# Softmax of a graph kernel with single scans and a split score load; message pass with twelve buffers and flags on another queue

## What was changed

The softmax does each long scan once: a scan forward, then one backward over its result, and the pieces' ends are exchanged for both sides at once; their effect is added with masks (`lead`, `trail`) and two combined operations. The division is replaced by a logarithm, a difference and a second exponential; differences and ScalarE's functions go in four chunks. Folding and transposing become one matmul per column (`edge_major_pe`), which the first pass uses as well. Scores are loaded in four parts, three of them during the score pass, in which the masks are built too. The message pass has a ring of 12 message buffers in place of 4, loads five ahead, the first five during the softmax, and its flags are loaded from GpSimd's queue.

```diff
-        def fold_pe(pe, src, rowt, n):
-            ...
-        def fold_act(a, rowt, n, scale=1.0):
-            ...
+        def edge_major_pe(pe, src, w, ready):
+            for j in range(2 * TB):
+                if j in ready:
+                    pe.wait_ge(kinds_up, ready[j])
+                b, c = divmod(j, CPB)
+                last = pe.matmul(ps[4 + j // TB][:, (j % TB) * PCS:(j % TB + 1) * PCS], src[:, 512 * b + c:512 * (b + 1):CPB],
+                                 w[:, :], start=True, stop=True)
+            last.then_inc(edge_major, 1)
...
+        def load_messages(sp, i, u):
+            gated(sp, scaled, through(scaled, i, u + 1 - BODY))
+            sp.dma_start(G2[:, u % BODY], msg2[i * BODY + u]).then_inc(messages_in[u % BODY], 16)
...
+                @block.gpsimd
+                def _(g):
+                    def body(i, u, left):
+                        gated(g, scanned, through(scanned, i, u + 1 - FLAGS))
+                        g.dma_start(hold[:, u % FLAGS, :], hold2[i * BODY + u].unsqueeze(1).to_broadcast([2, D, BLK])
+                                    ).then_inc(hold_in[u % FLAGS], 16)
+                    pair_blocks(g, body)
                 @block.sync
                 def _(sp):
                     def body(i, u, left):
-                        b = i * BODY + u
-                        gated(sp, scanned, through(scanned, i, u + 1 - FLAGS))
-                        sp.dma_start(hold[:, u % FLAGS, :], hold2[b].unsqueeze(1).to_broadcast([2, D, BLK])
-                                     ).then_inc(flag_in[u % FLAGS], 16)
-                        gated(sp, scaled, through(scaled, i, u - 3))
-                        sp.dma_start(G2[:, u % 4], msg2[b]).then_inc(messages_in[u % 4], 16)
+                        if left >= AHEAD:
+                            load_messages(sp, i, u + AHEAD)
...
+        def load_scores(n):
+            def load(sp):
+                (_, p0), (turn, p1) = parts[n - 1:n + 1]
+                if turn:
+                    for j, s in enumerate(stored):
+                        sp.wait_ge(s, sent[s.num] + 16 * (p1 * BPP // 4))
+                for r in range(4):
+                    sp.dma_start(PA[r * PCS + p0:r * PCS + p1, 0:PL], score_d[r].rearrange("(i f) -> i f", i=PCS)[p0:p1, :]
+                                 ).then_inc(s_in, 16)
+            return load
+        sweep("score", tab8_d, idx8_d, side={
+            "vector": {1: piece_caps, 3: lead_mask, 5: trail_mask, 7: piece_flag_rows},
+            "tensor": {4: piece_flags_pe}, "sync": {7: load_scores(1), 12: load_scores(2)},
+            "sync_end": load_scores(3)})
...
-                scan_pieces(v, b_, capp, small[0:PQ, 7, 0:1], a_, ALU.min, ALU.max, -BIG, False)
-                L.step(v, v.tensor_tensor(b_, b_, last_of_run[:, :], ALU.mult))
-                scan_pieces(v, c_, same_next, small[0:PQ, 6, 1:2], b_, ALU.mult, ALU.add, 0.0, True)
-                L.step(v, v.tensor_tensor(a_, a_, c_, ALU.subtract))
-                ...
-                L.step(v, v.reciprocal(b_, c_))
-                L.step(v, v.tensor_tensor(a_, a_, b_, ALU.mult))
+                L.step(v, v.tensor_tensor_scan(c_, cap_prev, a_, -BIG, ALU.min, ALU.max))
+                L.step(v, v.tensor_tensor_scan(c_[:, back], cap_next[:, back], c_[:, back], -BIG, ALU.min, ALU.max))
+                across(1, c_, cap_rows, -BIG, ALU.min, ALU.max)
+                L.step(v, v.scalar_tensor_tensor(c_, cap_lead, scol[:, 2:3], c_, ALU.min, ALU.max))
+                v.wait_ge(trail_up, 2)
+                L.step(v, v.scalar_tensor_tensor(c_, cap_trail, scol[:, 3:4], c_, ALU.min, ALU.max))
+                for j in range(CH):
+                    L.step(v, v.tensor_tensor(chunk(a_, j), chunk(a_, j), chunk(c_, j), ALU.subtract))
+                    v.sem_inc(exp_req, 1)
+                v.wait_ge(exp_done, CH)
+                L.step(v, v.tensor_tensor_scan(c_, same_prev[:, :], b_, 0.0, ALU.mult, ALU.add))
+                L.step(v, v.tensor_tensor(c_, c_, last_of_run[:, :], ALU.mult))
+                L.step(v, v.tensor_tensor_scan(b_[:, back], same_next[:, back], c_[:, back], 0.0, ALU.mult, ALU.add))
+                across(2, b_, all_rows, 0.0, ALU.mult, ALU.add)
+                L.step(v, v.scalar_tensor_tensor(b_, lead, scol[:, 2:3], b_, ALU.mult, ALU.add))
+                for j in range(CH):
+                    L.step(v, v.scalar_tensor_tensor(chunk(b_, j), chunk(trail, j), scol[:, 3:4], chunk(b_, j), ALU.mult, ALU.add))
+                    v.sem_inc(ln_req, 1)
+                for j in range(CH):
+                    v.wait_ge(ln_done, j + 1)
+                    L.step(v, v.tensor_tensor(chunk(a_, j), chunk(a_, j), chunk(b_, j), ALU.subtract))
+                    v.sem_inc(exp_req, 1)
```

More of the change, by code:

```diff
@@ L57 @@
 HALF = NBP // 2
+AHEAD = HALF % BODY
 EPS = 1e-5
@@ L114, in build @@
         xn = sb("xn", [NP, NK, D])
[L115 to L118, removed]
+        node_tiles = sb("node_tiles", [128, 3, NK, D])
+        hn, rn, gn = (node_tiles[0:NP, j] for j in range(3))
+        gn128 = node_tiles[:, 2]
         small = sb("small", [128, 8, 32])
@@ L121, in build @@
         fold = sb("fold", [PQ, PCS])
+        mean_fold = sb("mean_fold", [PQ, PCS])
         srow = sb("srow", [1, 3, PQ + 1])
@@ L129, in build @@
         scal = sb("scal", [128, NB * CPB])
-        G2 = G[:, :, :, :].rearrange("p r c w -> p (r c w)")[:, 0:4 * CPB * 2 * D].rearrange(
-            "p (s h c f) -> p s h c f", s=4, c=CPB, h=2)
+        G2 = G[:, :, :, :].rearrange("p r c w -> p (r c w)")[:, 0:BODY * CPB * 2 * D].rearrange(
+            "p (s h c f) -> p s h c f", s=BODY, c=CPB, h=2)
         GS2 = GS[:, :, :, :].rearrange("p s c (h f) -> p s c h f", h=2)
@@ L222, in carry_pe @@
             pe.matmul(ps[3][0:PQ, 0:1], init, ones[0:1, 0:1], start=True, stop=True).then_inc(carry_col, 1)
-        kinds_up = sem("kinds_up"); folded = sem("folded"); fold_out = sem("fold_out"); edge_major = sem("edge_major")
-        FC = PL // 512
+        kinds_up = sem("kinds_up"); edge_major = sem("edge_major")
         TB = BPP * CPB // 2
-        def fold_pe(pe, src, rowt, n):
[L230 to L236, removed]
+        def edge_major_pe(pe, src, w, ready):
             for j in range(2 * TB):
+                if j in ready:
+                    pe.wait_ge(kinds_up, ready[j])
                 b, c = divmod(j, CPB)
-                last = pe.transpose(ps[4 + j // TB][:, (j % TB) * PCS:(j % TB + 1) * PCS],
-                                    rowt[:, 512 * b + c:512 * (b + 1):CPB], ident[0:PCS, 0:PCS])
+                last = pe.matmul(ps[4 + j // TB][:, (j % TB) * PCS:(j % TB + 1) * PCS], src[:, 512 * b + c:512 * (b + 1):CPB],
+                                 w[:, :], start=True, stop=True)
             last.then_inc(edge_major, 1)
-        def fold_act(a, rowt, n, scale=1.0):
-            for j in range(FC):
-                a.wait_ge(folded, (n - 1) * FC + j + 1)
-                a.activation(rowt[:, 512 * j:512 * (j + 1)], ps[2 + j % 2][0:PCS, :], ACT.Copy, scale=scale).then_inc(fold_out, 1)
         def edge_major_out(v, dst, n):
@@ L429, in build @@
             "sync": {1: load_types, 4: store_indices, 7: exchange_ends, 9: load_kinds},
-            "scalar": {t: zero_fill(t) for t in range(1, TURNS)} | {
-                14: lambda a: (zero_fill(14)(a), fold_act(a, PA[0:PCS, 0:PL], 1))},
+            "scalar": {t: zero_fill(t) for t in range(1, TURNS)},
             "gpsimd": {1: node_numbers, 4: gather_rows},
             "tensor": {10: lambda pe: carry_pe(pe, 1, False), 12: lambda pe: carry_pe(pe, 2, True),
-                       14: lambda pe: fold_pe(pe, pc, PA[0:PCS, 0:PL], 1)},
+                       14: lambda pe: edge_major_pe(pe, pc, fold, {0: 1})},
             "vector": {2: count_rows, 6: find_ends, 8: lambda v: (index_runs(v), piece_flags(v)), 10: count_kinds,
@@ L570, in build @@
         flag_in = [sem(f"flag_in{j}") for j in range(FLAGS)]
+        hold_in = [sem(f"hold_in{j}") for j in range(FLAGS)]
         gathered = [sem(f"gathered{j}") for j in range(RING)]
@@ L574, in build @@
         msg_out = [sem(f"msg_out{j}") for j in range(RING)]
-        messages_in = [sem(f"messages_in{j}") for j in range(4)]
+        messages_in = [sem(f"messages_in{j}") for j in range(BODY)]
         turned_ = sem("turned_blocks")
@@ L586, in build @@
         progress = (turned_, scaled, scanned, heldt, held_up, joined, relued, mixed, backt, copied)
-        sent.update({s.num: 0 for s in (*idx_in, *flag_in, *gathered, *spread_in, *stored, *msg_out, *messages_in, *progress)})
+        sent.update({s.num: 0 for s in (*idx_in, *flag_in, *hold_in, *gathered, *spread_in, *stored, *msg_out, *messages_in, *progress)})
         def through(s, i, off):
@@ L666, in _ @@
                     all_blocks(sp, body, side.get("sync"))
+                    if "sync_end" in side:
+                        side["sync_end"](sp)
                     for j, s in enumerate(stored):
```

(134 more changed lines are left out.)

## What the kernel has to compute

```python
# third layer, per edge e = (src, dst), for 4 active rules
scores = (score_base[:, None] + score_rule) * scale           # [edges, 4]
m = segment_max(scores, dst); e = exp(scores - m[dst])
d = segment_sum(e, dst);      attn = e / d[dst]               # softmax over each node's edges
mean_attn = attn.mean(axis=1)
msg = (x_src @ W_r[edge_type])                                # [edges, 64]
out = segment_sum(msg * mean_attn[:, None], dst) + bias
...                                                           # layer norm, relu, residual; fourth layer
```

## The kernel as it stood

| What | us |
|---|---|
| time, median of 3 | 7324.41 |
| profiled execution: time / span | 7328.07 / 7326.3 |
| busy: TensorE / VectorE / ScalarE / GpSimd | 3536.2 / 2807.7 / 788.5 / 4867.5 |
| message pass, transposes before the scan (mean of 404) | 0.427 |
| message pass, transposes after the scan (mean of 404) | 0.430 |
| message pass, issue of the first message load on SyncE's queue | 0.47 |
| message pass, VectorE idle on message loads (5850 to 6150, 73 waits) | 157.9 |

### Profiler output for the unedited kernel

How to read it: one execution, slowest core, us unless ns; L and a number is a source line. 1 busy time by engine, 2 the same in 40 slices (tenths; PEclk the granted TensorE clock), 3 DMA queues, 4 the chain that set the end, 5 groups by cost and what they waited for, 6 DMA issues and landing times. The chain is left out here.

```text
span 7326.3 us, 71622 instructions
## 1 busy us (share of the span) xinstructions
PE 3536.2 (48%) x12764; PEld 1841.2 (25%) x12764; DVE 2807.7 (38%) x3210; ACT 788.5 (11%) x1748; POOL 4867.5 (66%) x5081
## 2 busy tenths in 40 slices
PE   2233243333334333334333334777774354799997
PEld 1111122222222222222222222222221233333332
DVE  3324422222222333332333332444445545566665
ACT  0000011000001000001000001111110011122221
POOL 5777776777775777776777773777773001777776
PEclk9999975555555555555555555555555555555555
DMA  4443332222222222222222223444442254344443
GB/s 107 92 127 94 94 94 51 66 66 66 66 65 56 66 66 66 66 66 63 66 66 66 66 66 94 126 128 128 128 127 74 85 159 126 95 110 110 110 111 88
DMA packets 781749, 653.53 MB, mean 89 GB/s; under 512 B 324944, under 2 KB 691691, under 8 KB 777553
## 3 DMA queue, kind: packets, MB, share of 16 engines
q0 software_dynamic: 163568, 194.15, 13.7%
q1 hardware_dynamic: 332533, 237.12, 11.9%
q10 hardware_dynamic: 285556, 221.26, 9.2%
HBM read 405.14 MB, written 246.81 MB: 89 GB/s over the span
## 5 line engine op out<-in xcount | busy, mean ns | idle before, releaser
L684 POOL DMA_INDIRECT G<-tab_d,idx x4848 | 4636.7, 956 | 1669.8 <-issue 1513.1
L708 PE MATMUL ps<-ident,G 128*64 128x128 f32 (+1 forms) x3232 | 838.5, 415 | 1760.2 <-issue 1131.2
L794 DVE TENSOR_TENSOR_SCAN run<-hold,run,ps 64x512 f32<-64x512 bf16 x808 | 1025.4, 1269 | 1505.7 <-PE ps L708 1490.6
L708 PE MATMUL ps<-ident,GS 128*64 128x128 f32 x1616 | 417.3, 413 | 1285.1 <-DVE GS L772 1285.1
L708 PEld LDWEIGHTS ps<-ident,G 128*64 128x64 f32 (+1 forms) x3232 | 445.9, 162 | 2303.4 <-issue 2246.3
L835 ACT ACTIVATE O<-ps 128x256 f32<-128x256 f32 x1010 | 386.9, 383 | 4539.9 <-PE ps L715 4525.2
L715 PE MATMUL ps<-ident,run 64*128 64x64 f32 x4040 | 742.3, 336 | 100.0 <-DVE run L794 72.3
L772 DVE TENSOR_TENSOR GS<-G,scal 128x256 f32<-128x256 f32 x404 | 172.3, 426 | 1420.4 <-DMA G<-tab_d,idx 1420.4
L715 PEld LDWEIGHTS ps<-ident,run 64*128 64x128 f32 x4040 | 566.3, 214 | 505.7 <-issue 503.6
L477 POOL DMA_INDIRECT gn<-scan_d,end_idx x150 | 149.9, 999 | 691.6 <-POOLq L886 594.9
L708 PEld LDWEIGHTS ps<-ident,GS 128*64 128x64 f32 x1616 | 216.1, 158 | 1380.4 <-issue 1350.8
(11 more groups left out here) (223 smaller groups left out, 1516.8 us busy)
## 6 DMA issues: line engine op xcount, KB each, us to landing
scan_d<-O ACTq DMA_DIRECT2D x1010, 128.0 KB
G<-tab_d,idx POOLq DMA_INDIRECT x4848
hold<-hold_d SPq DMA_DIRECT2D x1010, 64.0 KB
EX<-spread_d SPq DMA_DIRECT2D x404, 152.0 KB
spread_d<-PC ACTq DMA_DIRECT2D x28, 1152.0 KB
msg_d<-G ACTq DMA_DIRECT2D x202, 128.0 KB, 2.3
G<-msg_d SPq DMA_DIRECT2D x101, 256.0 KB, 9.7
scan_d<-O ACTq DMA_DIRECT2D x101, 256.0 KB
```

Source lines behind the costliest of these rows:

```text
L684: g.indirect_dma_start(G[:, u, c, 0:width], None, table, bass.IndirectOffsetOnAxis(ap=idx[:, u // GRP, q:q + 1], axis=0)).then_inc(gathere ...
L708: last = pe.transpose(ps[u % 2][0:W, c:BLK:CPB], src[:, c, cc], ident[:, :])
L794: v.tensor_tensor_scan(run[0:D, u % 2, :], flag, val, run[0:D, (u + 1) % 2, BLK - 1:BLK], *ops).then_inc(scanned, 1)
```

## Measured

Faster: a run takes 3.2% less time than it did.

The kernel takes 7088.03 us (median of 4, 7086.73 to 7088.98) where the kernel before takes 7324.6; the ratio is 0.9679, with a 95% interval from 0.9662 to 0.9696. The forecast was 7109 us. The total came out close, but the three stretches behind it did not: from the first and last instructions of the two traces,

The account below looks back on a forecast made before the run. The prediction held that nothing runs beside the softmax or the message pass, so their savings are the kernel's, with SyncE's full queue setting the message pass: 7324 - 80 - 135 = 7109 us, range 7065 to 7180.

Parts of the forecast that it names:

- the three terms of its sum: Whole kernel: softmax saves about 80 us, message pass about 135 us, side work in the score pass counts nothing.
- Message pass: Message pass: without flags on SyncE's queue, a block falls from about 4.1 to 2.8 us, saving about 135 us.
- 384 KB in 4.1 us: Message pass: SyncE's queue read as full, moving 384 KB per 4.1 us; 256 KB at that rate takes 2.7 us.
- 2.8 us a step without the flags: Message pass: 2.8 us for each of 101 blocks, five prefetched, with some contention from a third queue.
- Softmax: Between score and message pass: some 166 us become about 85, by fewer long scans and no reciprocal; saves about 80 us.
- Matmuls and copies: Softmax: a term of 4 us within the forecast of about 85 us.
- The wait for the last scores: Softmax: 3 us for the last score load, within the forecast of about 85 us.
- Work in the score pass: Score pass: side work hides behind GpSimd's gathers; nothing counted for it.
- The rival named in the forecast: Message pass: GpSimd flag load costs 5.0 us, adding 0.9 us on 101 blocks; kernel 7335 us; chance of slower 0.02.
- the slower level: Message pass: TensorE's transposes counted at 0.43 us each, eight in two overlapped groups of 1.1 us.
- 2.5 us of TensorE a block: Message pass: TensorE needs about 2.5 us a block for eight transposes in two overlapped groups.

Follow-up runs that it names:

- run 128*128: Not a follow-up run: in the profile rows of TensorE's transposes, `run` is an operand's name and 128*128 stands after it; no kernel was changed or timed under it.

## Looking back

### Why the forecast of the time held, and which of its steps did not

The time fell from 7324.6 to 7088.03 us, ratio 0.9679 (0.9662 to 0.9696). The forecast of 7109 us, with a range of 7065 to 7180, held, but in part by luck: of the three terms of its sum one missed in its mechanism, one in its size, and one that was taken as zero was not.

**The main cause is the flag load of the message pass.** Each step loaded flags for 128 partitions out of two rows of DRAM, with one DMA on the queue that also brings the messages. That DMA kept about two of the sixteen DMA engines: in the trace of the kernel before the traffic stands at 47 GB/s, with a tenth of the engines busy, for about half of every 4.1 us step, against 300 and more when all of them work. The next message load could not enter the queue meanwhile: its issue took 2.807 us at the median. With nothing changed in the kernel before but that load cut into two loads of 64 partitions from one row each, on the same queue and with the same bytes, the kernel took 7131.72 us in place of 7324.17, and the pass 225.3 us in place of 416.1. In the changed kernel, where the load goes out from GpSimd's queue, the pass takes 224.6 us; with the load put back on the messages' queue it takes 431.0. So the queue matters as well as the shape of the load. Why the load does little harm on GpSimd's queue is shown only in part. There it no longer stands ahead of the messages. It is not held to two engines over the whole pass either, for 128 KB at 47 GB/s would take 2.8 us (an estimate from these rows) and a step takes 2.2. That one such load reaches all sixteen engines is not shown, and its packets make it doubtful: in the first 2.4 us in which they move, with three loads issued, two or fewer are under way for 97% of the time; in the steady pass it is mostly two to four, and never more than eight.

The Trainium skill's page "DMA: Bandwidth & Descriptors", section "Why a DMA increments its semaphore by 16 and not by 1", states a rule that fits: a DMA is spread over the largest number of engines, at most 16, that divides the slowest dimension of both sides. Worked out from that rule, two rows by 128 partitions give 2, and one row repeated 64 times into 64 partitions gives 16. The traces agree with it, 47 GB/s in the flat stretches before and 292 on average with the load cut in two (5780 to 5980 us). The section has an exception for some direct copies from GpSimd's queue; no run here shows whether it holds for this load.

**Message pass, 80% of the gain: right in direction, wrong in mechanism.** The forecast read a queue that was never at rest, correctly, and took its 384 KB in 4.1 us for the rate of a queue; so it expected 2.8 us a step without the flags, and 135 us saved. The pass saved 191.5 us: the queue had no such rate, it waited for two engines. A step takes 2.2 us now (224.6 us over 101), 640 KB at about 300 GB/s, and what ends last is the draining of the stores, 123.2 us of ScalarE's waiting in the 190 us looked at. The ring of 12 buffers and the early loads add nothing to it: with four buffers and no early load the kernel took 7081.47 us, and with the flags back on the old queue, in their old form, and the ring of 12 kept, 7290.96.

**Softmax: mechanism right, size off.** Forecast was a saving of 80 us by halving the long scans, dropping the reciprocal (25.8 us) and loading the scores early; it is 64.6. The long instructions cost about what they did before (8.69 us a scan; 4.48 us a combined operation, where a product took 4.42). Two small terms were mis-sized. "Matmuls and copies", taken as 4 us, hold 64 matmuls that take 15.13 us; 12.1 us of that lie after the last exponential, and with the copies it is 15.6 us from there to the first scaling of the message pass. The wait for the last scores, taken as 3 us, is 9.3, from the last score copy at 5614.1 to the first scan at 5623.4.

**Work in the score pass: taken as free, it cost 17 us.** The forecast said that building the masks hides behind GpSimd's gathers. But the gathers set the length of the score pass: they follow one another with 0.30 us between them. And a gather beside a mask scan on VectorE took 10.50 and 9.44 us in place of 0.94. With the two scans moved behind the score pass the last score copy started at 5595.8 in place of 5613.6, and the kernel took 7080.2 us. The Trainium skill's page "SBUF — State Buffer", section "SBUF: two separate sides", says that a VectorE instruction with two inputs in SBUF and a GpSimd instruction that reads SBUF exclude each other for a whole instruction. The trace agrees in that the long gathers last as long as the scans beside them: the second runs from 4893.00 to 4902.44, its scan from 4893.02 to 4901.68; the first ends at 4774.08, behind its scan (to 4772.69) and the mask's next instruction on VectorE (to 4773.96). The same section gives the shared port to whichever of the two starts first; here both gathers had started ahead of the scan, by 0.45 and 0.02 us, and were still the ones held up. That the two SBUF inputs are what does it was not tried.

The rival named in the forecast, that a flag load on GpSimd costs 5.0 us a block, did not come: it takes 0.79 us to issue.

The surplus in the pass (56 us) covered the two shortfalls (15 and 17 us); it is by this luck that a sum with a wrong mechanism came within 21 us of the time.

### What to carry to other kernels

A queue that never rests is not yet a rate. Look at the DMA share in slices shorter than one step of the loop: flat stretches at a small, constant share were here the sign of a load spread over few engines. Two cures worked: changing the shape of that load, a few lines (pass 225.3 us), or giving it a queue of its own (224.6). More buffers behind it on the same queue did not (431.0). Work put "for free" beside a stage must be held against the engine that bounds the stage: even on another engine it can hold that one up, and the longest instruction of the bounding engine (not its mean) shows it.

### What the runs showed of the hardware beyond that

TensorE's granted clock differs between the two profiles. Windows of the kernel before and then of the kernel after, each with length, busy us and instructions of TensorE, its weight loads, VectorE, ScalarE and GpSimd, then granted clock, DMA share and GB/s:

```profile
1500.00:2000.00 500.00, 171.08 (x800) 109.71 (x800) 127.46 (x102) 38.30 (x100) 378.11 (x401) 0.50 0.29 66
...
5780.00:6160.00 380.00, 201.44 (x736) 132.93 (x736) 179.71 (x277) 54.92 (x92) 0.00 (x0) 0.50 0.50 159
```

```profile
1500.00:2000.00 500.00, 170.74 (x803) 109.32 (x802) 127.64 (x103) 38.30 (x100) 378.05 (x401) 1.00 0.29 66
...
5720.00:5730.00 10.00, 4.34 (x18) 3.16 (x16) 3.92 (x7) 1.20 (x2) 3.30 (x5) 0.50 1.09 210
5730.00:5740.00 10.00, 7.08 (x38) 5.95 (x39) 9.73 (x16) 2.26 (x4) 3.36 (x5) 0.73 1.20 269
...
5730.00:5930.00 200.00, 133.99 (x736) 114.26 (x736) 173.73 (x278) 54.32 (x91) 72.23 (x92) 0.80 1.09 298
...
5804.50:5809.90 5.40, 5.27 (x24) 4.88 (x24) 3.27 (x6) 1.79 (x3) 1.58 (x2) 0.50 1.09 297
```

Between 1500 and 2000 us, where the gathers set the pace, the clock is 0.50 in one run (1.2 GHz) and 1.00 in the other (2.4 GHz), and TensorE is busy for the same 171 us: the level made no difference there. In the message pass it is 0.50 before; after, it is 0.50 in the first 10 us and 0.80 on average from 5730 to 5930, and goes between the two levels within that stretch. Four transposes take 0.60 to 0.72 us at the upper level and 1.06 to 1.11 at the lower, which is what they take in the kernel before. The time hardly hangs on it: of the four runs of the kernel after, three had a mean granted clock of 0.834 to 0.837 and one 0.674, all within 7086.73 to 7088.98 us.

The prediction had counted with the slower level, and with 2.5 us of TensorE a block at it, above the 2.2 us that a step takes now. That was too high. From 5804.5 to 5809.9 us, at a granted clock of 0.50, the transposes back of one step after another start 1.74 and 1.96 us apart:

```profile
5804.59 1.10 PE L918 MATMUL ps<-ident,run 128*128 128x128 f32 x4 [2.89 <-ACT O L957]
...
5806.33 1.06 PE L918 MATMUL ps<-ident,run 128*128 128x128 f32 x4
...
5808.29 1.11 PE L918 MATMUL ps<-ident,run 128*128 128x128 f32 x4
```
